# Attention values in a fused decoder block: split 16-bit probabilities replaced by unsplit fp32 weights

### What is the reference?

```python
# x [4,256,512]; 32 query heads, 8 key/value heads, head dim 16; fp32
q, k = _apply_rope(q, cos, sin), _apply_rope(k, cos, sin)
scores = jnp.einsum('bhqd,bhkd->bhqk', q, repeat(k, 4)) * scale
scores = jnp.where(causal, scores, jnp.finfo(scores.dtype).min)
attn = jax.nn.softmax(scores, axis=-1)
out = jnp.einsum('bhqk,bhkd->bhqd', attn, repeat(v, 4))
x = _layernorm(x + out @ w_o.T)
# gated low-rank experts: base matmul, softmax gate with threshold, adapters
x = _layernorm(x + ffn(x))
```

### Which lines change?

The probabilities stay unsplit fp32 (`prob`) and are loaded as weights of fp32 matmuls; unsplit fp32 values and the column of ones (17 columns) stream. All splitting of probabilities and values goes, the PSUM result is one product instead of three parts, and VectorE multiplies it by the reciprocal straight into `attn`, which now has two buffers. The lags of the pipeline shrink by one step, and the constant that scaled the probabilities for fp16 is gone.

```diff
-VC = 3 * DH + 1
+VC = DH + 1
-LAG_ST, LAG_SPLIT, LAG_PV, LAG_GATHER = 4, 5, 6, 6
-STEPS = UNITS + 2 * G
+LAG_ST, LAG_PV, LAG_GATHER = 4, 5, 5
+STEPS = UNITS + LAG_PV + G + 1
...
-            return {1: (-1, 1, 3), 2: (5, 7, 9), 3: (12, 13, 17)}[b]
+            return {1: (-1, 1, 3), 2: (5, 7, 9), 3: (11, 12, 16)}[b]
...
             def values(u):
-                pe.wait_ge(p1_done, u + 1)
-                pe.wait_ge(p2_dve, u + 1)
-                pe.wait_ge(p2_pool, u + 1)
+                pe.wait_ge(masked, 2 * u + 2)
...
                         for c, kb in at:
-                            for pp in (p1, p2):
-                                last = pe.matmul(dst, pp[:, i, c:c + P], v[kb], start=(kb == 0 and pp is p1),
-                                                 stop=((c, kb) == at[-1] and pp is p2))
+                            last = pe.matmul(dst, prob[:, i, c:c + P], v[kb], start=kb == 0, stop=(c, kb) == at[-1])
...
             def exps(u, late):
-                        act.wait_ge(p2_dve, u - PROBS + 1)
-                        act.wait_ge(p2_pool, u - PROBS + 1)
+                        act.wait_ge(pv_done, u - PROBS + 1)
...
-            def first_part(u):      # ScalarE
-                act.activation(p1[:, i, :], prob[:, u % PROBS, :], ACT.Copy).then_inc(p1_done, 1)
...
-            def second_part(u):     # VectorE; the same on GpSimd for the last 512 columns
-                dve.tensor_tensor(p2[:, i, c], prob[:, u % PROBS, c], p1[:, i, c], ALU.subtract).then_inc(p2_dve, 1)
...
             def gather(u):          # VectorE
-                dve.tensor_reduce(o_sum[:, i, :, :], o_view[:, :, 0:3 * DH].rearrange("p n (c d) -> p n d c", c=3),
-                                  AX.X, ALU.add).then_inc(o_evac, 1)
-                dve.reciprocal(o_inv[:, i, :], o_view[:, :, 3 * DH]).then_inc(o_evac, 1)
+                link(dve.reciprocal(o_inv[:, i, :], o_view[:, :, DH]))
+                dve.tensor_tensor(dst, src, inv, ALU.mult).then_inc(o_scaled, 1)
...
-            def scale(u):           # GpSimd
-                pool.tensor_tensor(dst, src, inv, ALU.mult).then_inc(o_scaled, 1)
```

More of the change, by code:

```diff
@@ L45 @@
 SCALE = 1.0 / math.sqrt(DH)
-LIFT = math.log(1024.0) / SCALE
 Q_PARTS = (0, 1, 0, 1, 2, 0)
@@ L92, in build @@
         k_aug = [sb(f"k_aug{i}", [ROWS + 2, G, S], BF16) for i in range(2)]
-        v_aug = sb("v_aug", [P, V_RING, NT, G, VC], BF16)
-        v_rest = sb("v_rest", [P, NT, G, DH], F32)
+        v_one = sb("v_one", [P, V_RING, NT, G, VC], F32)
         neg_max = sb("neg_max", [P, 2, NT, GROUP * R], F32)
@@ L97, in build @@
         prob = sb("prob", [P, PROBS, PCOLS], F32)
-        p1 = sb("p1", [P, 2, PCOLS], F16)
-        p2 = sb("p2", [P, 2, PCOLS], F16)
-        o_sum = sb("o_sum", [P, 2, NT * R, DH], F32)
         o_inv = sb("o_inv", [P, 2, NT * R], F32)
-        attn = sb("attn", [P, NT, D], F32)
+        attn = sb("attn", [P, 2, NT, D], F32)
         aT_hi, aT_lo = (sb(n, [P, NT, KC, P], F32R) for n in ("aT_hi", "aT_lo"))
@@ L150, in build @@
         score_full, score_free = sem("score_full"), sem("score_free")
-        st_full, exp_done, masked, p1_done = sem("st_full"), sem("exp_done"), sem("masked"), sem("p1_done")
-        p2_dve, p2_pool = sem("p2_dve"), sem("p2_pool")
-        pv_done, o_evac, o_scaled = sem("pv_done"), sem("o_evac"), sem("o_scaled")
+        st_full, exp_done, masked = sem("st_full"), sem("exp_done"), sem("masked")
+        pv_done, o_scaled = sem("pv_done"), sem("o_scaled")
         turn_hi = sem("turn_hi")
@@ L425, in values @@
                 b, g = divmod(u, G)
-                i = u % 2
-                pe.wait_ge(p1_done, u + 1)
-                pe.wait_ge(p2_dve, u + 1)
-                pe.wait_ge(p2_pool, u + 1)
+                i = u % PROBS
+                pe.wait_ge(masked, 2 * u + 2)
                 if g == 0:
-                    pe.wait_ge(v_step, 3 * (b + 1))
+                    pe.wait_ge(v_step, b + 1)
                 if u == 0:
@@ L434, in values @@
                 if u:
-                    pe.wait_ge(o_evac, 2 * u)
-                v = [v_aug[:, b % V_RING, t, g, :] for t in range(NT)]
+                    pe.wait_ge(o_scaled, u)
+                v = [v_one[:, b % V_RING, t, g, :] for t in range(NT)]
                 for t in range(NT):
@@ L465, in turn @@
                 if kind == "attnT":
-                    turn_rows(task, attn[:, t, :], o_scaled, G * (b + 1))
+                    turn_rows(task, attn[:, b % 2, t, :], o_scaled, G * (b + 1))
                 if kind == "yT":
@@ L556, in qkv @@
                         act.wait_ge(pv_done, G * (b - V_RING + 1))
-                    v = v_aug[:, b % V_RING, :, :, :]
+                    v = v_one[:, b % V_RING, :, :, :]
                     src = acc[:, S:2 * S].rearrange("p (t g d) -> p t g d", t=NT, g=G)
                     act.activation(v[:, :, :, 0:DH], src, ACT.Copy).then_inc(v_step, 1)
-            def v_second(b):
-                act.wait_ge(acc_free, nth(("qkv", b, 2), ACC) + 1)
-                act.activation(v_aug[:, b % V_RING, :, :, DH:2 * DH], v_rest[:, :, :, :], ACT.Copy).then_inc(v_step, 1)
             def exps(u, late):
@@ L576, in exps @@
                     act.activation(prob[:, i, R * S:PCOLS], st_b[:, :], ACT.Exp, scale=SCALE).then_inc(exp_done, 1)
-            def first_part(u):
[L579 to L582, removed]
-                act.activation(p1[:, i, :], prob[:, u % PROBS, :], ACT.Copy).then_inc(p1_done, 1)
             def turned(task):
@@ L645, in split_second @@
                 act.activation(part[1][:, tiles_of(i), :], qk[:, tiles_of(i), :], ACT.Copy).then_inc(part_done[1], 1)
-            def split_probabilities(j):
-                if 0 <= j - LAG_SPLIT < UNITS:
-                    first_part(j - LAG_SPLIT)
             x_high(0)
@@ L663, in _ @@
             split_second(0, 2)
-            v_second(0)
             for j in range(STEPS):
@@ L668, in _ @@
                     turn(task)
-                if j < UNITS:
-                    split_probabilities(j)
                 for kind, b, t in before:
@@ L679, in _ @@
                     exps(j - LAG_ST, True)
-                if j >= UNITS:
-                    split_probabilities(j)
                 for task in turns(j, False):
@@ L693, in _ @@
                         gate(b)
-                    if kind == "qkv" and t == 2:
-                        v_second(b)
                 for kind, b, t in dense_of(j - 2):
@@ L739, in qkv @@
                 if i == 2:
-                    dve.wait_ge(v_step, 3 * b + 1)
+                    dve.wait_ge(v_step, b + 1)
                 tiles = 2 if i < 2 else 1
@@ L744, in qkv @@
                                         acc[:, 0:tiles * S].rearrange("p (i t) -> p i t", i=tiles), cos, ALU.mult)
[L745 to L748, removed]
                 ins.then_inc(acc_free, 1)
@@ L772, in max_parts @@
                 src = turn_ps[0:NT * GROUP * R, 0:P]
-                link(dve.tensor_scalar(m_part[0][:, :], src, LIFT, None, ALU.add))
-                dve.scalar_tensor_tensor(m_part[1][:, :], src, LIFT, m_part[0][:, :], ALU.add,
-                                         ALU.subtract).then_inc(turn_free, 1)
-            def second_part(u):
-                i = u % 2
-                dve.wait_ge(p1_done, u + 1)
-                c = slice(0, R * S)
-                dve.tensor_tensor(p2[:, i, c], prob[:, u % PROBS, c], p1[:, i, c], ALU.subtract).then_inc(p2_dve, 1)
+                link(dve.tensor_copy(m_part[0][:, :], src))
+                dve.tensor_tensor(m_part[1][:, :], src, m_part[0][:, :], ALU.subtract).then_inc(turn_free, 1)
             def gather(u):
+                b, g = divmod(u, G)
                 i = u % 2
                 dve.wait_ge(pv_done, u + 1)
-                if u >= 2:
-                    dve.wait_ge(o_scaled, u - 1)
-                dve.tensor_reduce(o_sum[:, i, :, :], o_view[:, :, 0:3 * DH].rearrange("p n (c d) -> p n d c", c=3),
-                                  AX.X, ALU.add).then_inc(o_evac, 1)
-                dve.reciprocal(o_inv[:, i, :], o_view[:, :, 3 * DH]).then_inc(o_evac, 1)
+                link(dve.reciprocal(o_inv[:, i, :], o_view[:, :, DH]))
+                if b >= 2 and g == 0:
+                    dve.wait_ge(turn_full, nth(("attnT", b - 2, NT - 1), TURN) + 1)
+                dst = attn[:, b % 2, :, g * R * DH:(g + 1) * R * DH].rearrange("p t (r d) -> p t r d", r=R)
+                src = o_view[:, :, 0:DH].rearrange("p (t r) d -> p t r d", t=NT)
+                inv = o_inv[:, i, :].rearrange("p (t r) -> p t r", t=NT).unsqueeze(3).broadcast_to([P, NT, R, DH])
+                dve.tensor_tensor(dst, src, inv, ALU.mult).then_inc(o_scaled, 1)
             def turned(task):
@@ L895, in _ @@
                 dve.memset(k_aug[i][ROWS:ROWS + 2, :, :], 1.0).then_inc(ones, 1)
-            dve.memset(v_aug[:, :, :, :, 3 * DH:VC], 1.0).then_inc(ones, 1)
+            dve.memset(v_one[:, :, :, :, DH:VC], 1.0).then_inc(ones, 1)
```

(13 more changed lines are left out.)

### What does the profiler show before the change?

One profiled execution on the slowest core, in us unless ns is written; L12 is line 12 of the kernel. 1 busy time (PEld: TensorE's weight loads), 2 busy tenths in 40 slices (PEclk: granted clock), 3 DMA queues, 4 the chain that ended last, 5 costly groups with the idle time before them and its releaser, 6 DMA issues.

```text
span 330.7 us, 6715 instructions
## 1 busy us (share of the span) xinstructions
PE 252.2 (76%) x2648; PEld 210.9 (64%) x2648; DVE 210.2 (64%) x394; ACT 161.2 (49%) x235; POOL 190.1 (57%) x239
## 2 busy tenths in 40 slices
PE   7836059996489679499869679996959976887894
PEld 6736048885468468377768447765847755776773
DVE  7572036677466887097866967887797963654434
ACT  5361103568174865455566624666734685603321
POOL 1032114498579786479789714689844689811502
PEclk9995759997979798789979879999989997899999
DMA  7308970239921079500004990100200002001001
GB/s 270 113 0 94 118 184 2 66 75 119 167 78 35 1 99 118 91 1 2 4 0 55 121 132 3 64 4 1 68 1 2 33 35 63 2 2 65 0 2 63
DMA packets 13231, 19.46 MB, mean 59 GB/s; under 512 B 2448, under 2 KB 5520, under 8 KB 13200
## 3 DMA queue, kind: packets, MB, share of 16 engines
q1 hardware_dynamic: 13200, 19.03, 32.3%
HBM read 8.93 MB, written 2.10 MB: 33 GB/s over the span
## 4 chain that ended last, share of the span: by engine, by line
PE 28%; DMA 15%; POOL 14%; ACT 12%; DVE 11%; SPq 11%; issue 7%; POOLq 0%; DVEq 0%; ACTq 0%
DMA k_aug<-part 7%; DMA q_aug<-m_part 6%; SPq L257 5%; ACT p L583 4%; POOL p L1014 4%; SPq L260 4%; PE acc L315 4%; POOL prob L1007 4%; PE acc L317 4%; PE acc L316 4%; PE acc L483 3%; PE score L397 2%; ACT prob L573 2%; PE turn L458 2%; DMA x_tok<-in_wqkv 2%
## 5 line engine op out<-in xcount | busy, mean ns | idle before, releaser
L762 DVE TENSOR_REDUCE neg_max<-score 128x2 f32<-128x512 f32 (+1 forms) x96 | 63.9, 670 | 41.8 <-PE score L400 41.7
L397 PE MATMUL score<-k_aug,q_aug 96*128 96x128 bf16 (+1 forms) x256 | 48.8, 265 | 24.5 <-DVE neg_max L762 12.4
L1014 POOL TENSOR_TENSOR p<-prob,p 128x512 f16<-128x512 f32 x32 | 48.4, 1512 | 17.8 <-ACT p L583 17.1
L1007 POOL TENSOR_SCALAR_AFFINE_SELECT prob<-prob 128x512 f32<-128x512 f32 x64 | 49.2, 791 | 13.4 <-ACT prob L573 13.3
L781 DVE TENSOR_TENSOR p<-prob,p 128x1024 f16<-128x1024 f32 x32 | 44.2, 1382 | 15.8 <-ACT p L583 15.6
L583 ACT ACTIVATE p<-prob 128x1536 f16<-128x1536 f32 x32 | 47.3, 1478 | 12.8 <-POOL prob L1007 12.8
L397 PEld LDWEIGHTS score<-k_aug,q_aug 96*128 96x128 bf16 x256 | 26.8, 105 | 37.5 <-DVE neg_max L762 18.1
L400 PE MATMUL score<-mask_b,ident_b 128*128 128x128 bf16 x256 | 45.9, 232 | 0.0
L573 ACT ACTIVATE prob<-st_a 128x1024 f32<-128x1024 f32 x32 | 32.4, 1013 | 5.1 <-PE st_a L419 5.0
L483 PE MATMUL acc<-ident_b 128*128 128x128 bf16 x360 | 28.0, 246 | 7.4 <-DVE v_rest L746 3.8
L315 PE MATMUL acc<-xT_hi,wq_hi 128*128 128x256 f32 x68 | 22.2, 327 | 12.5 <-DVE xT_lo L725 10.4
(11 more groups left out here) (177 smaller groups left out, 625.4 us busy)
## 6 DMA issues: line engine op xcount, KB each, us to landing
q_aug<-part SPq DMA_DIRECT2D x24, 256.0 KB, 8.2
xT_raw<-in_xT SPq DMA_DIRECT2D x4, 512.0 KB, 6.8
x_tok<-in_x SPq DMA_DIRECT2D x4, 512.0 KB, 7.5
out<-raw SPq DMA_DIRECT2D x8, 256.0 KB, 2.0
k_aug<-part SPq DMA_DIRECT2D x24, 64.0 KB, 7.7
raw<-in_wqkv SPq DMA_DIRECT2D x3, 384.0 KB, 5.2
raw<-in_wo SPq DMA_DIRECT2D x4, 256.0 KB, 11.8
q_aug<-m_part SPq DMA_DIRECT2D x64, 2.0 KB
```

The costliest lines, as they stand in the source:

```text
L397: pe.matmul(score[use % 2][:, i * width:(i + 1) * width], q[0:ROWS, R * g + r, t * P:(t + 1) * P], k[0:ROWS, g, 0:width], start=True, stop ...
L762: dve.tensor_reduce(neg_max[:, n % 2, t, at:at + heads], score[use % 2][:, :].rearrange("p (h k) -> p h k", h=heads), AX.X, ALU.max, negat ...
L1007: pool.affine_select(out=v, in_=v, compare_op=ALU.is_ge, fill=0.0, base=0, pattern=[[0, R], [1, P]], channel_multiplier=-1).then_inc(maske ...
L1014: pool.tensor_tensor(p2[:, i, c], prob[:, u % PROBS, c], p1[:, i, c], ALU.subtract).then_inc(p2_pool, 1)
```

### How long did it take before?

| | before |
|---|---|
| time, median of 3 | 333.63 us (332.43 to 334.72) |
| span of the profiled execution | 330.7 us |
| mean granted TensorE clock | 0.902 of full speed |
| TensorE busy, 0 to 40 us | 21.14 us |
| TensorE busy, 80 to 120, 120 to 160, 160 to 200 us | 30.28, 31.36, 31.24 us, clock 0.90, 0.87, 0.87 |
| TensorE busy, 200 to 240, 240 to 280 us | 35.71, 32.16 us, clock 1.00, 0.91 |
| TensorE busy, 280 to 331 us | 39.98 us, clock 0.96 |
| TensorE idle for the transfers of the maxima (`q_aug<-m_part`) | 12.3 us, 4 times |
| TensorE idle for the first operand transfer (`k_aug<-part`) | 11.8 us, once |

### Did it help?

The edit cost 12.0% of the run time.

The changed kernel takes 376.49 us, median of 4 runs (372.64 to 386.42), against 333.44 us before: ratio 1.120, 95% interval 1.113 to 1.127. Medians here are over all executions of a kernel and ratios over its fast ones (here 372.64 and 374.62 us; the other two, 378.36 and 386.42 us, had a lower granted clock), so a ratio can differ by a per cent from the quotient of two medians. The profiled execution has a span of 370.9 us at a mean granted TensorE clock of 0.858; before it was 330.7 us at 0.902.

A forecast was written before the change was run, and what follows sets the result against it. It took TensorE, then the passing of probabilities from ScalarE to GpSimd, to bound the pipelined steps. 334 + 58 (fp32 products) - 33 (gaps, lags, stalls and clock) = 359 us, taken as 357, range 325 to 388.

The forecast's parts named there:

- fp32 products on TensorE: TensorE's 768 16-bit matmuls, 26.5 us, become 12 fp32 matmuls a unit, 84 us for 32 units.
- two loads of 0.11 us: Each fp32 product on TensorE loads high and low halves of its weights: 0.22 us each, 2.6 us a unit.
- That 17 columns hide behind the loads: In each fp32 product on TensorE, streaming the 17 columns is mostly hidden behind the weight loads of 0.22 us.
- The clock: TensorE's clock rises from 0.87 as it pauses less; with fewer stalls this saves some 10 us.
- The closed gaps: Most short gaps on TensorE close: some 10 to 20 us of the span, 15 to 20 us in the sum.
- the waits for transfers: TensorE's waits for transfers, 12.3 and 11.8 us, stay as they are.
- the passing of probabilities from ScalarE to GpSimd: ScalarE's split (1.48 us) passed to GpSimd's subtraction (1.51 us on average) leaves TensorE short gaps.
- +58 us of products: Work added to TensorE by fp32 products: 84 us for 32 units where 16-bit ones took 26.5 us.
- the 4 us for the shorter lags: Shorter lags of the pipeline save perhaps 4 us at the end of the kernel.
- The freed engines: ScalarE loses 47.3 us, GpSimd 48.4 us, VectorE its share of the split; none of these binds any longer.
- The way to the other side: fp32 matmuls at the transposes' 0.13 us, 50 us in all: kernel about 325 us; faster by over 1% had 0.17.

### Why was the prediction right, and where its sum was off?

The forecast was slower by 7%, 357 us with a range of 325 to 388 us; the kernel took 376.5 us, 12 to 13% slower (ratio 1.120, and 1.129 by the medians). The cause that it named, fp32 products on TensorE, is the main one. The sum fell short because it gave back time for a clock that was to rise and fell: the fall cost up to some 20 of the 43 us of loss.

**The main cause: fp32 probabilities as weights are loaded twice, slowly, and TensorE binds.** The forecast took two loads of 0.11 us for each of the 12 products of a unit, from the distance of other matmuls with four-byte weights. The trace after has two loads and two matmuls for each product, 0.110 us apart at full clock. The products' busy time went from 26.5 to 95.9 us. That this is the loss, and all of it, three runs show. With bf16 products in as many matmuls as before, and the rest of the change, the kernel took 308.7 us, 68 us less than the changed one. With one load for each product (fp32 with its low half dropped) it took 326.1 us, 50 us less; 45 us of that is the products' busy time, 50.7 for 95.9 us. And fp32 products in the old kernel, all its splitting of probabilities kept, took it to 381.3 us. That the load sets the distance of 0.110 us, and not some fixed price of a four-byte matmul, is argued and not isolated: loads and matmuls come in pairs in every run. It is not the streaming, as the next paragraph says.

The Trainium skill bears on both halves of this. "TensorE: Matmul & The Clock Gate", section "Weight-path perf modes — Fast Weight Load (FWL) and DoubleRow", has the fast load for 128 weights of a type other than fp32; the traces agree: 24.7 us for 768 fp16 loads, 0.032 us each, against 0.110 us from one fp32 load to the next.

```profile
L443 PEld LDWEIGHTS o_ps<-v_aug,p 128*128 128x128 f16 x768 | 24.7, 99 | 8.7 <-issue 8.0
```

The Trainium skill's page "FP8 and Floating Point Precision", section "TensorE Precision Notes", gives true fp32 four passes (high and low with high and low); the trace shows two records for a product, which is consistent with two passes in each, but it does not show the passes.

**That 17 columns hide behind the loads: right.** With 49 and with 64 columns in place of 17 the products' busy time was 95.2 and 95.7 us, for 95.9 us.

**The clock: wrong sign, and the second cause.** The forecast had it rise from 0.87 in the middle of the run, because TensorE would pause less, and took some 10 us off for that and fewer stalls. TensorE did pause less (busy 88% of the span, after 76%), but the mean granted clock fell from 0.902 to 0.858. With the two levels, 1.2 and 2.4 GHz, the time at the lower one is 2 x (1 - clock) x span: 65 us before, 105 us after. Work at the lower level takes up to twice as long, so 40 us more of it cost at most 20 us, an estimate from these rows. It is seen behind a batch of products: the batch runs at full clock, 24 records in 2.80 us; then 512-column matmuls start 0.43 us apart in place of 0.23 us, at a granted clock of 0.50. So most of this cost does not stand in the products' own time, other lines bear it.

That the clock can be had back shows in the kernel with 49 columns in place of 17, the added ones read by nothing: the same products' time, 2 x (1 - 0.910) x 355.4 = 64 us at the lower level, and 353.0 us for 376.5 us. Some 23 us, over half of the loss of 43 us, went back with columns of no use; that is rather more than the fall had cost, since between 150 and 320 us this kernel had a clock of 0.95, the one before the change 0.94, and the changed one 0.87. Sixty-four columns gave 351.0 us. Spreading the products among score matmuls left it at 374.6 us, so this order inside a step does not mend it. The Trainium skill's page "TensorE: Matmul & The Clock Gate", section "What's actually happening", says that activity releases the throttle, by how busy TensorE has been; the busy time of the records does not show that here, as the clock fell from 1.00 to 0.50 between 204 and 210 us with no idle time of TensorE in between, and with 17 and with 49 columns it was equally busy from 150 to 320 us (165.2 and 164.6 us).

**The closed gaps: right in kind, too small in size.** The forecast closed 10 to 20 us of TensorE's gaps (15 to 20 in its sum), and left the waits for transfers at 12.3 and 11.8 us. TensorE's idle time fell by 35 us. The wait for the first operand transfer stayed (11.9 us), but the one for the transfers of the maxima fell from 12.3 to 2.4 us, presumably since TensorE arrives there later. The forecast put the gaps down to the passing of probabilities from ScalarE to GpSimd. TensorE waited for that only 4.1 us; its largest wait was for VectorE's row maxima, 12.4 us before and 0.7 us after, where VectorE had the subtraction of the other 1024 columns (44.2 us) to do beside the maxima.

Set against the spans: the forecast had +58 us of products, the trace +69.4 us, partly since some batches ran at the lower clock (32 batches at 2.80 us are 89.6 of the 95.9 us). It had no rise for TensorE's other work, which took 6.2 us more, though with bf16 products the same schedule needs less (238.7 - 24.2 = 214.5 us against 327.8 - 95.9 = 231.9 us). And it took off 33 us in all for gaps, lags, stalls and clock, close to the 35 us by which the idle time fell. So the gaps made good, by luck, what the clock was to give, and the 15 us by which the profiled span exceeds the forecast's sum (330.7 + 58 - 33 = 355.7 us) are the 11 us of products and the 6 us of other work, less 2. No run isolates the 4 us for the shorter lags.

**The freed engines.** GpSimd, VectorE and ScalarE lost 80, 46 and 44 us. With 16-bit products this is worth 25 us, the shorter lags included (308.7 against 333.4 us). With fp32 products it is worth about 5 us (376.5 against 381.3 us; 7 us by the ratios), as TensorE sets the pace in either case.

**The way to the other side did not come.** It had fp32 products at the 0.13 us of a transpose, 325 us in all. That is about the price of one load, and the kernel with one load for each product took 326.1 us, with 50.7 us of products: the estimate of the time was sound, the condition was not met.

What stays open: what in these kernels lets the clock fall, as columns streamed and sums written to PSUM grew together in the runs that raised it; and how the 5 to 7 us between old work kept and dropped divide between lags and waits.

### What carries over to other kernels?

When a change turns 16-bit weights into fp32, cost it by loads: two for each product at the distance of four-byte loads in the trace, here the same from 17 to 64 columns. (Whether the operands are better swapped when so few columns stream, no run here tested.) Before counting what other engines are freed of, ask whether TensorE will still wait for them: the same relief was worth 25 us here with cheap products and 5 to 7 us with dear ones. And do not forecast a higher clock from "TensorE is busier" alone: here fp32 loads with 17 columns against them cost a second time, on other lines.

### What was not expected of the hardware?

- The granted clock fell although TensorE was busy without a break (204 to 212 us: 8.00 of 8.00 us busy, clock 1.00, 0.83, 0.50, 0.81). Raising the streamed columns from 17 to 49 against the same loads raised the mean from 0.858 to 0.910 and took 23.5 us off.
- Up to 64 columns, extra ones behind an fp32 load cost no time: 95.9, 95.2 and 95.7 us of products with 17, 49 and 64 columns.
- GpSimd's masking, untouched by the change, went from 791 to 650 ns an operation with the subtractions of VectorE and GpSimd gone, and took 841 ns in the kernel with fp32 products that kept them; which of the two subtractions does it, no run tells.
